# Routed expert tiles taken in pairs, with the last 48 hidden rows of two tiles in one transpose and two 64-row products

**Profiler page.** One profiled execution on the slowest core, in us unless ns is written; L12 is line 12 of the kernel. 1 busy time (PEld: TensorE's weight loads), 2 busy tenths in 40 slices (PEclk: granted clock), 3 DMA queues, 4 the chain that ended last, 5 costly groups with the idle time before them and its releaser, 6 DMA issues.

```text
span 642.2 us, 15606 instructions
## 1 busy us (share of the span) xinstructions
PE 577.5 (90%) x3719; PEld 404.7 (63%) x3720; DVE 330.2 (51%) x1148; ACT 342.6 (53%) x770; POOL 371.9 (58%) x490
## 2 busy tenths in 40 slices
PE   3789999999998688699999999999999999999960
PEld 2436666666665343587777777777777777777740
DVE  4667777777777545363344434444444444434410
ACT  4687777777777566213444444444444444444430
POOL 6225766666667726550566656666566656656662
PEclk9999999999999959889999999999999999999995
DMA  3445656666666628433656566666566556563206
GB/s 108 128 135 173 214 207 207 212 210 214 208 220 228 230 83 269 170 126 99 103 101 112 99 103 107 105 104 106 102 105 107 99 97 112 101 106 77 62 2 131
DMA packets 76906, 88.03 MB, mean 137 GB/s; under 512 B 19280, under 2 KB 67152, under 8 KB 76624
## 3 DMA queue, kind: packets, MB, share of 16 engines
q1 hardware_dynamic: 53520, 57.27, 30.2%
q0 software_dynamic: 23360, 30.46, 25.1%
HBM read 47.81 MB, written 46.14 MB: 146 GB/s over the span
## 4 chain that ended last, share of the span: by engine, by line
PE 82%; ACT 4%; DMA 3%; DVE 3%; issue 3%; POOL 2%; SPq 0%; POOLq 0%; DVEq 0%; ACTq 0%
PE ps L717 24%; PE ps L795 9%; PE ps L793 9%; PE ps L740 7%; PE ps L705 5%; PE ps L785 5%; PE ps L949 4%; PE ps L749 3%; PE ps L869 3%; PE ps L695 3%; PE ps L829 3%; PE ps L864 2%; PE ps L836 2%; ACT pr_or_xT_sg L572 2%; PE ps L913 1%
## 5 line engine op out<-in xcount | busy, mean ns | idle before, releaser
L717 PE MATMUL ps<-wgu_s,pr_or_xT_sg 128*128 x512 | 172.7, 460 | 0.0
L487 POOL DMA_INDIRECT out<-qT_or_xg_yy,ixa x64 | 99.5, 1554 | 80.1 <-issue 31.9
L487 POOL DMA_INDIRECT acc<-qT_or_xg_yy,ixa x64 | 99.4, 1553 | 63.0 <-ACT qT_or_xg_yy L661 24.3
L1035 DVE TENSOR_TENSOR at_n2T_or_h<-pr_or_xT_sg,ps 128x176 f32<-128x176 f32 x128 | 43.2, 338 | 145.8 <-ACT pr_or_xT_sg L553 145.8
L717 PEld LDWEIGHTS ps<-wgu_s,pr_or_xT_sg 128*128 128x128 f32 x512 | 87.3, 190 | 27.0
L1116 DVE TENSOR_REDUCE nm<-ps 128x4 f32<-128x512 f32 x128 | 87.3, 685 | 33.1 <-PE ps L829 32.6
L661 ACT ACTIVATE qT_or_xg_yy<-ps,wj 128x256 f32<-128x256 f32 x128 | 60.8, 475 | 70.9 <-PE ps L795 70.9
L553 ACT ACTIVATE pr_or_xT_sg<-ps 128x176 f32<-128x176 f32 x128 | 40.7, 318 | 102.8 <-PE ps L717 102.8
L572 ACT ACTIVATE pr_or_xT_sg<-ps 128x512 f32<-128x512 f32 x128 | 74.9, 597 | 33.9 <-PE ps L869 33.0
L793 PE MATMUL ps<-wdn_s,n_rem_or_hT 128*128 x256 | 76.1, 379 | 0.0
L795 PE MATMUL ps<-wdn_s,n_rem_or_hT 128*128 x256 | 76.1, 379 | 0.0
(11 more groups left out here) (158 smaller groups left out, 876.9 us busy)
## 6 DMA issues: line engine op xcount, KB each, us to landing
qT_or_xg_yy<-slot_rows SPq DMA_DIRECT2D x128, 146.0 KB
wgu_s<-wgu SPq DMA_DIRECT2D x16, 704.0 KB
wdn_s<-wdn SPq DMA_DIRECT2D x32, 256.0 KB
slot_rows<-ones SPq DMA_DIRECT2D x32, 128.0 KB
xq<-x SPq DMA_DIRECT2D x16, 128.0 KB, 3.5
xr<-x SPq DMA_DIRECT2D x16, 128.0 KB, 2.1
out<-x SPq DMA_DIRECT2D x16, 128.0 KB, 1.7
n_transposed<-at_n2T_or_h SPq DMA_DIRECT2D x16, 128.0 KB
```

Of the source, the lines that this page charges most:

```text
L487: g.indirect_dma_start(acc_d[r % 2], bass.IndirectOffsetOnAxis(ap=ixa[:, r:r + 1], axis=0), yy[:, r % 4, :], None, bounds_check=T - 1, oob ...
L717: last = t.matmul(ps[:, GB + w, 0:GU], x[:, c * P:(c + 1) * P], wgu_s[:, bass.ds(e, 1), c, :].rearrange("p a f -> p (a f)"), start=(c == 0 ...
```

**Old kernel.**

| what | us |
|---|---|
| median of 3 runs (642.31 to 648.63) | 643.06 |
| profiled execution, its own time | 644.07 |
| its span | 642.2 |
| TensorE busy | 577.5 (90%) |
| VectorE busy | 330.2 (51%) |
| ScalarE busy | 342.6 (53%) |
| GpSimd busy | 371.9 (58%) |
| routed adds of GpSimd, two groups of 64 | 99.5 and 99.4, 1.55 each |
| TensorE busy between 380 and 500 us | 118.85 of 120 |

**Reference program.**

```python
scores = softmax(x2d @ wg_router.T)
topk_w, topk_idx = top_k(scores, 6)
topk_w = topk_w / (sum(topk_w) + 1e-20)
...
g = einsum('ecd,edf->ecf', xe, w_gate)
u = einsum('ecd,edf->ecf', xe, w_up)
ye = einsum('ecf,efd->ecd', silu(g) * u, w_down)
y = sum(y_tok.reshape(T, 6, D) * topk_w[..., None], axis=1)
sh = silu(x2d @ ws_gate) * (x2d @ ws_up) @ ws_down
return y + sh
```

**Patch.** Two tiles form a pair q, and each slot handles a pair: TensorE transposes the hidden rows of pair q+1 and the input of pair q+3, does gate and up of pair q+2 and down of pair q. The first 128 hidden features of each tile have a transpose each; the last 48 of both tiles lie side by side, padded to 64 each, and share one. The down product of these is done with 64 rows of the array for each tile, the first tile's in rows 0 to 63, the second's in rows 64 to 127. Both must find their weights in the same rows, so VectorE copies the second tile's weights from rows 64 to 127 of the expert's array, in which the 48 rows now stand twice, to one of four buffers at fixed places. Index and weight of the routed rows are taken right behind the copy of the transposed input, ahead of the gating, into 16 columns where there were 8 and 4. The transposed input and hidden rows have one PSUM bank each, and down has four. The loops go over 8 pairs, and GpSimd's over 16 tiles; rows are loaded for a pair at a time. The diff, cut to its core, without the removed lines of functions that are shown above:

```diff
+        wends = [xq[:, 0, :], xq[:, 1, :], xr[:, 0, :], xr[:, 1, :]]
         cb = sb("cb", [P, 2, KV * DH])
-        hT = sb("n1_rem_or_hT", [P, 2, D])
-        n1, rem = [hT[:, i, :].rearrange("p (h d) -> p h d", d=DH) for i in range(2)]
...
+        sg = nr[:, :, 0:FF]
...
+        hT = prx[:, 13 * D:16 * D].rearrange("p (u t) -> p u t", u=2)
...
+        hp = hh[:, :, :].rearrange("p u d -> p (u d)")
+        hp2 = hp[:, 2 * P:3 * P].rearrange("p (w f) -> p w f", w=2)
...
-        XB, GB, HB, YB = 0, 2, 4, 6
+        XB, HB, GB, YB = 0, 1, 2, 4
...
+            def load_pair(q, r):
+                if not isinstance(q, int) or q >= 2:
+                    sp.wait_ge(sig["x_tr"], q - 1)
+                    sp.wait_ge(sig["wj_ready"], 2 * q - 2)
+                    sp.wait_ge(sig["ixa_ready"], 2 * q - 2)
+                for w in range(2):
+                    t = 2 * (r % 2) + w
+                    row_at = nc.values_load(rtab[0:1, bass.ds(2 * q + w, 1)], engines=(mybir.EngineType.SP,), min_val=0,
+                                            max_val=(NEXP - 1) * REGION + CAP,
+                                            skip_runtime_bounds_check_because="a region's start and a minimum with its size")
+                    sp.dma_start(xg[:, t, :], xe_d.rearrange("e p c -> (e p) c")[bass.ds(row_at, P), 0:XCOLS]
+                                 ).then_inc(g_in[t], 16)
...
+            def silu(q, w):
+                act.wait_ge(sig["gu"], 2 * q + w + 1)
+                if not isinstance(q, int) or q > 0:
+                    act.wait_ge(sig["h_ready"], 3 * q)
                 a.activation(sg[:, w, :], ps[:, GB + w, 0:FF], ACT.Silu).then_inc(sig["sg_ready"], 1)
...
+            def result(q, m, r):
+                act.wait_ge(sig["dn"], q + 1)
+                for w in range(2):
+                    t = 2 * (r % 2) + w
+                    act.wait_ge(sig["wj_ready"], 2 * q + w + 1)
+                    if not isinstance(q, int) or q >= 2:
+                        act.wait_ge(y_st[t], 64 * m + 16 * (r // 2))
+                    else:
+                        act.wait_ge(ys_st[t], 32 if t < 2 else 16)
+                    a.activation(yy[:, t, :], ps[:, YB + t, 0:D], ACT.Copy,
+                                 scale=wj[:, 2 * r + w:2 * r + w + 1]).then_inc(sig["y_ready"], 1)
+            def turn(q, m, r):
+                act.wait_ge(sig["h_tr"], q + 1)
+                if not isinstance(q, int) or q >= 2:
+                    act.wait_ge(sig["dn"], q - 1)
+                a.activation(hT[:, r % 2, :], ps[:, HB, 0:3 * P], ACT.Copy).then_inc(sig["hT_ready"], 1)
+            def pair(q, m, r):
+                n1_, n2_ = later(q, m, r, 1), later(q, m, r, 2)
                 if n1_:
                     turn(*n1_)
                 if n2_:
-                    silu(*n2_)
-                result(i, m, r)
-            silu(1, 0, 1)
+                    silu(n2_[0], 0)
+                    silu(n2_[0], 1)
+                result(q, m, r)
...
+            def x_transposes(q, m, r):
+                for w in range(2):
+                    for c in range(2):
+                        last = t.transpose(ps[:, XB, w * D + c * P:w * D + (c + 1) * P],
+                                           xg[:, 2 * (r % 2) + w, c * P:(c + 1) * P], idf[:, :])
                 last.then_inc(sig["x_tr"], 1)
-            def expert_of(j):
-                return nc.values_load(etab[0:1, bass.ds(j, 1)], engines=(mybir.EngineType.PE,), min_val=0, max_val=NEXP - 1,
-                                      skip_runtime_bounds_check_because="a sum of 31 comparisons")
-            def gate_up(i, m, r, e):
-                w = r % 2
-                x = xT[:, w, :]
-                for c in range(2):
-                    last = t.matmul(ps[:, GB + w, 0:GU], x[:, c * P:(c + 1) * P],
-                                    wgu_s[:, bass.ds(e, 1), c, :].rearrange("p a f -> p (a f)"),
-                                    start=(c == 0), stop=(c == 1))
-                last.then_inc(sig["gu"], 1)
...
+            def gate_up(q, m, r, e):
+                for w in range(2):
+                    for c in range(2):
+                        last = t.matmul(ps[:, GB + w, 0:GU], xT[:, r % 2, w * D + c * P:w * D + (c + 1) * P],
+                                        wgu_s[:, bass.ds(e[w], 1), c, :].rearrange("p a f -> p (a f)"),
+                                        start=(c == 0), stop=(c == 1))
+                    last.then_inc(sig["gu"], 1)
...
+            def h_transposes(q, m, r):
+                for j in range(3):
+                    last = t.transpose(ps[:, HB, j * P:(j + 1) * P], hp[:, j * P:(j + 1) * P], idf[:, :])
                 last.then_inc(sig["h_tr"], 1)
-            def down(i, m, r, e):
-                w = r % 2
-                t.matmul(ps[:, YB + w, 0:D], hT[:, w, 0:P],
-                         wdn0_s[:, bass.ds(e, 1), :].rearrange("p a f -> p (a f)"), start=True, stop=False)
-                t.matmul(ps[:, YB + w, 0:D], hT[:, w, P:2 * P],
-                         wdn1_s[:, bass.ds(e, 1), :].rearrange("p a f -> p (a f)"), start=False, stop=True).then_inc(sig["dn"], 1)
+            def down(q, m, r, e):
+                for w in range(2):
+                    t.matmul(ps[:, YB + 2 * (r % 2) + w, 0:D], hT[:, r % 2, w * P:(w + 1) * P],
+                             wdn0_s[:, bass.ds(e[w], 1), :].rearrange("p a f -> p (a f)"), start=True, stop=False)
+                t.matmul(ps[:, YB + 2 * (r % 2), 0:D], hT[0:HALF, r % 2, 2 * P:3 * P],
+                         wdn1_s[0:HALF, bass.ds(e[0], 1), :].rearrange("p a f -> p (a f)"), start=False, stop=True)
+                t.matmul(ps[:, YB + 2 * (r % 2) + 1, 0:D], hT[HALF:P, r % 2, 2 * P:3 * P], wends[r % 4][HALF:P, :],
+                         start=False, stop=True).then_inc(sig["dn"], 1)
...
+            def pair(q, m, r):
+                n1_, n2_, n3_ = [later(q, m, r, k) for k in (1, 2, 3)]
                 if r == 0:
-                    expert[0], expert[1] = expert_of(i), expert_of(n1_[0])
+                    expert[0], expert[1] = experts_of(q), experts_of(n1_[0])
                 if n2_:
-                    expert[2] = expert_of(n2_[0])
+                    expert[2] = experts_of(n2_[0])
                     pe.wait_ge(sig["xT_ready"], n2_[0] + 1)
-                pe.wait_ge(sig["hT_ready"], i + 1)
+                pe.wait_ge(sig["hT_ready"], q + 1)
+                pe.wait_ge(sig["wd_ready"], q + 1)
                 if n3_:
                     rows_in(*n3_)
-                    x_transpose(*n3_)
                 if n1_:
-                    h_transpose(*n1_)
+                    pe.wait_ge(sig["h_ready"], 3 * n1_[0] + 3)
+                    h_transposes(*n1_)
+                if n3_:
+                    x_transposes(*n3_)
                 if n2_:
                     gate_up(*n2_, expert[2])
-                down(i, m, r, expert[0])
+                down(q, m, r, expert[0])
                 expert[0], expert[1] = expert[1], expert.get(2)
...
+            def x_copy(q, m, r):
+                dve.wait_ge(sig["x_tr"], q + 1)
+                if not isinstance(q, int) or q >= 2:
+                    dve.wait_ge(sig["gu"], 2 * q - 2)
+                v.tensor_copy(xT[:, r % 2, :], ps[:, XB, :]).then_inc(sig["xT_ready"], 1)
+            def take_rows(q, m, r):
+                for w in range(2):
+                    t, j = 2 * (r % 2) + w, 2 * r + w
+                    e = nc.values_load(etab[0:1, bass.ds(2 * q + w, 1)], engines=(mybir.EngineType.DVE,), min_val=0,
+                                       max_val=NEXP - 1, skip_runtime_bounds_check_because="a sum of 31 comparisons")
+                    if not isinstance(q, int) or q >= 8:
+                        dve.wait_ge(sig["y_ready"], 2 * q + w - 15)
+                    v.tensor_copy(wj[:, j:j + 1], xg[:, t, bass.ds(WCOL + e, 1)]).then_inc(sig["wj_ready"], 1)
+                    if not isinstance(q, int) or q >= 8:
+                        dve.wait_ge(y_st[t], 64 * m + 16 * (r // 2) - 48)
+                    v.tensor_tensor(ixa[:, j:j + 1], xg[:, t, ICOL:ICOL + 1].bitcast(U32), gone[:, bass.ds(2 * q + w, 1)],
+                                    ALU.bitwise_or).then_inc(sig["ixa_ready"], 1)
+                if not isinstance(q, int) or q >= 4:
+                    dve.wait_ge(sig["dn"], q - 3)
+                v.tensor_copy(wends[r % 4][HALF:P, :], wdn1_s[HALF:P, bass.ds(e, 1), :].rearrange("p a f -> p (a f)")
+                              ).then_inc(sig["wd_ready"], 1)
...
+            def gated(q, w):
+                dve.wait_ge(sig["sg_ready"], 2 * q + w + 1)
+                if w == 0 and (not isinstance(q, int) or q > 0):
+                    dve.wait_ge(sig["h_tr"], q)
+                v.tensor_tensor(hp[:, w * P:(w + 1) * P], sg[:, w, 0:F0], ps[:, GB + w, FF:FF + F0],
+                                ALU.mult).then_inc(sig["h_ready"], 1)
+            def gated_ends(q):
```

(132 more changed lines are left out.)

45 lines of the change are left out of this document (5 added, 40 removed).

**Predicted.** TensorE was taken to bound the routed stage, at 4.97 us per two tiles over 64 pairs. Saving 0.33 us a pair gives -21 us, and filling adds 2: 643 - 21 + 2 = 624 us, between 610 and 639.

**Outcome.** Change in run time: -1.0%.

The changed kernel took 637.79 us, the median of four runs (634.55 to 641.63), and the kernel before 643.0 us in the same comparison. The ratio is 0.9898, 95% interval 0.9849 to 0.9947: a gain of about 1%, where 624 us had been forecast. The profiled execution took 641.63 us and is the slowest of the four.

What follows compares the result with a forecast made beforehand.

Steps and rivals of the forecast that it cites:

- the 0.33 that were forecast: TensorE in the routed stage: one h transpose less and overlapped last down products save 0.33 us a pair, 21 us.
- GpSimd's adds, 1.55 us each, fit 2.3 us a tile: GpSimd in the routed stage: its adds, 1.55 us each on the page, fit 2.3 us a tile.
- Filling by pairs costs about 2 us: Ends of the routed stage: filling by pairs and two adds at the very end cost about 2 us once.
- The last two products in three passes instead of four, -0.22 us a pair: A pair's last two down products, on opposite array halves: 0.65 us instead of 0.87, as two middle passes overlap.
- One transpose less, -0.11 us: TensorE's h transposes in the routed stage: three a pair instead of four, -0.11 us a pair.
- The rival that was named, a late gating that makes it slower: VectorE's longer queue delays gating 0.5 us a pair, taking back 32 us: about 655 us; slower by over 1%: 0.08.

**Why the prediction missed.**

The forecast was 624 us, that is a gain of 19; measured were 5.2 us by the medians and 6.6 by the ratio. Faster by over 1% had been held likely, and the kernel ended at 1%: inside the range of 610 to 639 us, with a third of the gain.

**The main cause of the outcome.** Two losses ate most of the gain, and the forecast had one at nothing and the other at 2 us. GpSimd's adds, each of which waits until the one before it to the same accumulator has landed, held the faster kernel back by 5.8 us, and the first add came 7.5 us later than before. TensorE did become faster by 0.31 us a pair, near the 0.33 that were forecast, but two thirds of that never reached the end. In the profiles of the routed stage, from its first transposes to the last add:

| | us |
|---|---|
| first to last add, 320.7 before and 300.2 in the changed kernel with four accumulators (steps of 5.09 and 4.78 us a pair) | -20.5 |
| first add later, 9.8 to 17.3 | +7.5 |
| two accumulators instead of four, 317.5 to 323.3 until the last add | +5.8 |
| sum, 330.5 to 323.3 until the last add | -7.2 |

The forecast had -21 for the steps, nothing for the accumulators and +2 for the fill.

**"GpSimd's adds, 1.55 us each, fit 2.3 us a tile" was the step that failed, by 5.8 us.** It priced the adds by GpSimd's busy time and left out the chain through their landings. An add may start only when the one two tiles before it, to the same accumulator, has landed: about 3.85 us from start to landing, and 0.94 to 1.3 us more until the next one starts. That makes 4.8 to 4.9 us a pair as a rule, whatever TensorE does, and up to 5.35 in a stretch of seven such turns whose mean was 4.95. The Trainium skill, page "DMA: Bandwidth & Descriptors", in its rules for kernel authors, says that an accumulating DMA reads its destination and writes it later with nothing held in between, and to wait for the earlier one's semaphore; so the wait can't just be dropped. No run here dropped it; the way out that was run is more accumulators. With four accumulators instead of two (and two of them left out of the last sum) the changed kernel's step fell from 4.85 to 4.78 us, ScalarE no longer waited for landings (69.6 us in 200 before), and the stage became 5.8 us shorter, while the kernel before with four accumulators gained nothing. (The 5.8 us are from one profile of each; the timed ratios, 0.9898 and 0.9809, are as far apart, with intervals that overlap.) The limit lay just under the old step of 5.09 us and was invisible there but for a few waits. This much could have been read ahead: the page gives adds 1.55 us of busy time, the median from issue to landing in the trace of before is 3.7 to 3.8 us, and two adds there that waited for a landing started 4.76 and 4.68 us behind the one before to the same accumulator.

**"Filling by pairs costs about 2 us" was the second step that failed, too small by 5.5 us.** The stagger of three slots was kept and each slot made twice as long. Before the first down product TensorE now does gate and up of six tiles, not three, and the transposes of the third pair waited 1.4 us for a load. The first add came 7.5 us later. That is the account of the profiles; no run took the loss away. It is not bought back by moving only the first pair's down product forward: with down and results of pair 0 taken first, and the load ahead of a store that it had stood behind, the first add came 2.7 us earlier and the time stayed (0.9897 of before, against 0.9898). TensorE still waited 1.2 us for the load, which then waited for VectorE to take the first pair's index and weight out of the same buffer.

**"The last two products in three passes instead of four, -0.22 us a pair" was right for the two products by luck, and wrong in mechanism and effect.** It let the second product's first pass run beside the first one's second pass. The halves run side by side in both passes instead, which by the forecast would have meant two passes' time and 610 us. But a pass took 0.32 us from start to start, not 0.22, and the products take 0.64 us where full ones take 0.86. The three transposes behind them then took 0.48 us instead of 0.33, so that the net is 0.08 us a pair: 5.1 us over the stage with four accumulators (322.6 to 317.5), where 14 had been forecast, and no more than 3.2 with two. In the timeline the weights of the first such transpose are loaded only when it starts, and so are those of the first half product behind full ones; behind full products the load of a full transpose stands 0.21 us ahead of it. The Trainium skill, page "TensorE: Matmul & The Clock Gate", part 3, "The mechanism", says that a weight load overlaps running products only where the row groups differ, and names the background weight buffer as a second way. A full transpose behind two half products shares rows with both, and its load isn't hidden; but one behind full products shares all rows and its load is hidden, so the trace doesn't bear the first statement out by itself. That the load is what costs the 0.15 us was not isolated by a run.

**"One transpose less, -0.11 us" held.** With full down products and four accumulators the pair took 4.86 us. Two tiles took 4.97 us in the chain of the kernel before between two turns of its loops, and 4.97 less 0.11 is 4.86.

**The loops were not in the forecast.** The kernel before lost about 0.45 us at each turn of a loop over 8 tiles, 0.11 us a pair. With its loops over 16 tiles and nothing else it took 0.9944 of its time (interval 0.9902 to 0.9986), 4.7 us less in the stage. The changed kernel's loops turn half as often for the same tiles, and with four accumulators every 8 pairs took 4.78 us a pair, with no delay at a turn. So the 0.31 us of the step are about 0.11 from the loops, 0.11 from the transpose saved and 0.08 from the 64-row products. The forecast's 0.33 was near the sum by compensation: the 64-row products over by 0.14, the loops left out with 0.11. That was luck.

**The rival that was named, a late gating that makes it slower, did not come.** TensorE waited 15.2 us in 200 for the gated ends in the changed kernel, but with four accumulators that wait was gone. ScalarE takes its work in order, and a result that waits for a landing keeps the next silu behind it, so that the wait was a consequence of the hold.

**What to carry to other kernels.**

Before speeding up the busiest engine, price the loops that run beside it from start to start and not by busy time: an accumulating DMA's turn is issue, landing and restart (here 3.85 + 0.94 us for two tiles), and it stood about 5% under the old step. Compare the step that is hoped for with each such turn.

Larger units in a staggered pipeline can save overhead in each step and cost it back in the fill; with 64 steps, 7.5 us are 0.12 us a step. And look at what stands behind a part that is made shorter: two thirds of its gain went here to the instruction behind it.

**What the runs showed of the hardware.**

- Two 64-row float32 products on opposite halves of the array started together to within 0.01 us, in both passes, but with 0.32 us from pass to pass, against 0.22 in a full product of the same 256 columns. Three transposes over all rows took 0.48 us behind them and 0.33 behind full products. The weight load of the first half product behind full ones, and that of the first full transpose behind halves, started together with its product (451.63 and 452.26 us); from full to full it started 0.21 us ahead (449.96 and 450.17).
- A turn of a loop over 8 tiles cost TensorE about 0.45 us on the chain in the kernel before, and a turn over 16 tiles about 0.35; in the changed kernel no such delay was seen, and why is open.
- The median from the start of an indirect accumulating add of up to 128 rows of 1 KB to its landing was 3.7 to 3.9 us in mid-stage, while GpSimd was busy with it for 1.55 us. The last adds, which move next to nothing, still took 2.7 us: between 590 and 600 us the changed kernel's five adds moved under 0.01 MB in 576 packets.
